# An audio tower layer on one core: the second bias in VectorE's rounding, the last group in four parts, a new order

## The chip, the cores and the metric

One core of a Trainium2 chip. The metric is the device time of one execution in microseconds. All work is on the engines of this core: TensorE (matrix products), VectorE, ScalarE, GpSimd, and SyncE, which issues most DMAs.

## What is computed

The input x is 32 sequences of 375 rows and 256 features. Three stages follow, with h0 the 8 taps of a low-pass filter:

```
h = lowpass(lowpass(x))                      # stride 2 each: 375 -> 191 -> 99 rows
n = layernorm(h)
h = h + softmax((n Wq)(n Wk)^T / 16) (n Wv)  # single head, 256 features
n = layernorm(h)
u = round256(n w1 + b1)                      # 256 -> 1024; round256: to multiples of 1/256
g = round256(piecewise_linear_gelu(u))       # 33 breakpoints on [-4, 4], 0.25 apart
out = h + round256(g w2 + b2)                # 1024 -> 256
```

Matrix products of the feed-forward part need nearly float32 accuracy, so operands are split in a high and a low part, both in a reduced format that TensorE takes in one pass.

## The kernel before, in words

**Tiling.** The 32 sequences are 8 groups of 4. The 99 rows of a sequence lie as 4 blocks of 25 lanes in a stride of 32 (token-major, 128 partitions) or as 100 packed columns (feature-major, 400 columns for a group). The two low-pass steps are one banded matrix, built at the start from the taps: GpSimd writes indices (`number_of`, `lane_offset`, `column_of`, L331 to L338), VectorE turns them into two bands by comparing and multiplying with the taps (L724 to L767), and TensorE multiplies the bands (`lowpass_matrix`, L1116).

**Feed-forward of a group k.** `up_chunk(k, c)`, c = 0 to 7, makes 128 of the 1024 features for 400 columns in PSUM (`psH`, two halves in turn) by 6 matmuls. ScalarE's `quantize(k, c)` adds b1 and rounds to an integer `kq`; the next but one chunk waits for it, since it takes the same half. Four chunks are a part (q = 0 or 1). On a part of 1,600 elements per partition VectorE and ScalarE then work in turn: `segments` (breakpoint below), `gelu_here` and `gelu_next` (gelu at both breakpoints, ScalarE), `rests`, `slopes`, `rises`, `lines` (the interpolated value as an integer), and `unquantize` (ScalarE, to `gl_h`). `remainders` is a branch on a size flag; its body is not run here. `down(k, d, q)` adds a part's 4 chunks x 2 matmuls (w2 high and low) to output half d in `psB`. After the last part a ninth pair of operands, `b2_parts` against ones, adds the bias b2 (L1254). `round_out(k, d)` on ScalarE adds a large constant to round to 1/256, `transpose_out` brings the result to token-major form in `psA`, and `finish` on VectorE takes the constant off and adds h. For the last group `transpose_columns` and `finish_columns` do this per half.

**Pipeline.** Each engine has its own instruction list in a written order: `opening`, `iteration(k)` for k = 1 to 5, `closing`. In iteration k TensorE does the up projection of group k, the attention of f = k + 1, the low-pass of n = k + 2 and the down projection of e = k - 1. Engines meet in semaphores, which each helper waits for at its start; an engine that waits holds back everything behind it on its list. In the opening, group 0 is worked in two halves of two sequences (`half_...`). `keep_busy` issues matmuls of ones whose results nobody reads.

**GpSimd** computes the inverse standard deviations (`inverse_std`: an add, and a power operation), for groups at all times.

**DMAs.** SyncE's list: taps, x of group 0 in two halves, w_qkv in two pieces, w1, x of group 1, w2, then the x of further groups as `conv_done` frees their tile, and the stores, each as `finish` is done. ScalarE issues the three small bias loads first and two of the last stores at its end (`store_last_columns`).

**Part sizes.** L255 is `size = FC // (LAST_PARTS if k.n == NG - 1 else 2)` with FC = 8 chunks: only group 7 uses `LAST_PARTS`, which is 2 before.

## Time and profile before

| | us |
|---|---|
| median of 3 runs | 269.51 (268.9 to 269.81) |
| the profiled execution, its own time | 269.81 |
| its span, first to last instruction | 268.0 |
| TensorE busy (matmul) | 248.4 (93%), 1533 instructions |
| VectorE busy | 213.4 (80%), 364 |
| ScalarE busy | 209.3 (78%), 307 |
| GpSimd busy | 41.3 (15%), 68 |
| mean granted TensorE clock | 0.986 |

The first iteration begins at 62.61 us with `values` of group 2, the next at 91.42, 119.99, 148.54 and 177.10, the closing at 205.4. The chain of work that ended last is TensorE for 74% of the span, VectorE for 10%, ScalarE for 8%. Busy shares are means over stages with different limits; durations of matmuls overlap, so in the chain a matmul of 400 columns takes 0.18 us though its own duration is 345 ns.

### The profile page before, as it was taken

How to read it: one execution, taken by the hardware profiler on the slowest of the kernel's cores; microseconds unless marked ns; L12 is line 12 of the kernel's file. 1: busy time of each engine (PE TensorE's matmuls, PEld its weight loads, DVE VectorE, ACT ScalarE, POOL GpSimd, SP SyncE). 2: the span in 40 equal slices, each digit the busy share in tenths (PEclk: the TensorE clock that was granted, in tenths of full speed). 3: DMA queues.
4: the chain of work that ended last, by engine and by line, in shares of the span. 5: the costliest groups of instructions: out<-in, count | busy, mean ns of one | idle time of the engine just before them, and what ended most of it. 6: DMA issues, size and time to landing. Idle time of an engine off the chain costs nothing.

```text
span 268.0 us, 4286 instructions
## 1 busy us (share of the span) xinstructions
PE 248.4 (93%) x1533; PEld 222.6 (83%) x1533; DVE 213.4 (80%) x364; ACT 209.3 (78%) x307; POOL 41.3 (15%) x68
## 2 busy tenths in 40 slices
PE   5899769989999999999999999999999999999781
PEld 5566339978889997999799979999799998988780
DVE  6535785388999969998699959996899798999932
ACT  1147588896899869986999699988998898788530
POOL 5040312020006000420024002400060004000000
PEclk9599999999999999999999999999999999999999
DMA  5889738100063023601190018101000200002012
GB/s 144 246 274 311 205 106 253 35 0 2 0 196 90 1 61 100 187 4 49 25 272 2 14 50 263 23 0 61 4 0 4 61 0 2 0 0 63 0 47 74
DMA packets 21530, 21.63 MB, mean 81 GB/s; under 512 B 1038, under 2 KB 21252, under 8 KB 21509
## 3 DMA queue, kind: packets, MB, share of 16 engines
q1 hardware_dynamic: 21274, 21.24, 27.9%
q8 instruction: 13, 0.21, 0.3%
q10 hardware_dynamic: 235, 0.11, 0.2%
q14 instruction: 8, 0.07, 0.1%
HBM read 18.10 MB, written 3.24 MB: 80 GB/s over the span
## 4 chain that ended last, share of the span: by engine, by line
PE 74%; DVE 10%; ACT 8%; issue 3%; DMA 1%; POOLq 1%; POOL 0%; DVEq 0%; ACTq 0%
PE psH L1161 20%; PE psB L1246 13%; PE psB L1161 7%; PE psC L1161 6%; PE psC L1215 5%; PE psA L1182 4%; PE psA L1229 4%; PE psC L1191 2%; PE psB L1191 2%; ACT gl_h L414 2%; PE psA L1261 2%; DVE g L956 1%; DVE seg L963 1%; PE psC L1222 1%; ACT kq L501 1%
## 5 line engine op out<-in xcount | busy, mean ns | idle before, releaser
L1246 PE MATMUL psB<-gl_h,w_h 128*128 128x400 f32 x128 | 45.8, 358 | 2.7 <-ACT gl_h L414 2.7
L1161 PE MATMUL psH<-x_h,w_h 128*128 128x400 f32 x128 | 46.5, 364 | 1.6 <-ACT kq L501 1.5
L1161 PE MATMUL psH<-x_h,w_l 128*128 128x400 f32 x128 | 44.1, 344 | 0.0
L1246 PE MATMUL psB<-gl_h,w_l 128*128 128x400 f32 x128 | 44.0, 344 | 0.0
L1161 PE MATMUL psH<-x_l,w_h 128*128 128x400 f32 x128 | 43.9, 343 | 0.0
L501 ACT ACTIVATE kq<-psH,b_q 128x400 int32<-128x400 f32 x64 | 37.3, 594 | 4.4 <-PE psH L1161 3.1
L367 POOL TENSOR_TENSOR vareps<-moments,eps 128x4 f32<-128x4 f32 x14 | 11.6, 831 | 161.6 <-DVE moments L887 161.6
L1161 PEld LDWEIGHTS psH<-x_h,w_h 128*128 128x128 f32 x128 | 24.0, 188 | 7.9 <-issue 5.0
L956 DVE SCALAR_TENSOR_TENSOR g<-kq,g 128x1600 f32<-128x1600 int32 x16 | 29.2, 1825 | 0.5
L963 DVE SCALAR_TENSOR_TENSOR seg<-g 128x1600 int32<-128x1600 f32 x16 | 29.0, 1814 | 0.1
L949 DVE TENSOR_TENSOR g<-g 128x1600 f32<-128x1600 f32 x16 | 29.0, 1811 | 0.0
L414 ACT ACTIVATE gl_h<-seg 128x1600 fp32r<-128x1600 int32 x16 | 24.7, 1546 | 3.4 <-DVE seg L963 3.4
L1246 PEld LDWEIGHTS psB<-gl_h,w_h 128*128 128x128 f32 x128 | 24.1, 188 | 3.7 <-ACT gl_h L414 1.8
L516 ACT ACTIVATE g<-seg,next_seg 128x1600 f32<-128x1600 int32 x16 | 25.9, 1619 | 0.0
L509 ACT ACTIVATE g<-seg 128x1600 f32<-128x1600 int32 x16 | 24.7, 1542 | 1.1 <-DVE seg L937 1.1
L1246 PEld LDWEIGHTS psB<-gl_h,w_l 128*128 128x128 f32 x128 | 24.1, 188 | 0.1
L1161 PEld LDWEIGHTS psH<-x_l,w_h 128*128 128x128 f32 x128 | 24.1, 188 | 0.0
L1161 PEld LDWEIGHTS psH<-x_h,w_l 128*128 128x128 f32 x128 | 24.0, 188 | 0.0
L937 DVE TENSOR_SCALAR seg<-kq 128x1600 int32<-128x1600 int32 x16 | 15.9, 994 | 5.4 <-ACT kq L501 5.4
L373 POOL TENSOR_TENSOR rstd<-vareps,minus_half 128x4 f32<-128x4 f32 x14 | 18.7, 1334 | 0.6
L414 ACT ACTIVATE t<-psC 128x800 f32<-128x800 f32 (+1 forms) x9 | 7.2, 797 | 12.2 <-PE psC L1161 10.9
L1161 PE MATMUL psB<-wv_h,x_h 128*100 128x256 f32 x56 | 16.2, 289 | 0.0
(154 smaller groups left out, 524.2 us busy)
## 6 DMA issues: line engine op xcount, KB each, us to landing
xs<-in_x SPq DMA_DIRECT2D x14, 512.0 KB, 5.7
xs<-in_x SPq DMA_DIRECT2D x7, 448.0 KB, 4.1
xs<-in_x SPq DMA_DIRECT2D x7, 384.0 KB, 7.4
out<-h SPq DMA_DIRECT2D x21, 100.0 KB
g<-in_L_ffn_w SPq DMA_DIRECT2D x2, 1024.0 KB, 7.5
xs<-in_x SPq DMA_DIRECT2D x4, 256.0 KB, 4.6
out<-h SPq DMA_DIRECT2D x7, 96.0 KB
seg<-in_L_attn_W_qkv SPq DMA_DIRECT2D x1, 512.0 KB, 3.8
```

The source lines that it names most:

```text
L373: nc.gpsimd.tensor_tensor(rstd[:, n, :], vareps[:, n, :], minus_half[:, :], ALU.pow).then_inc(rstd_ready[n], 1)
L414: return nc.scalar.activation(dst, src, ACT.Copy, scale=scale)
L501: nc.scalar.activation(kq[:, q, c % HALF, :], psH[:, c % 2, 0:COLS], ACT.Identity, bias=b1_q[:, c:c + 1], scale=QUANT).then_inc(k_ready, 1)
L509: nc.scalar.activation(g0[:, half, chunks, :], seg[:, half, chunks, :], ACT.Gelu, scale=1.0 / QUANT)
L516: nc.scalar.activation(g1[:, half, chunks, :], seg[:, half, chunks, :], ACT.Gelu, bias=next_seg[:, 0:1], scale=1.0 / QUANT).then_inc(gelu_ ...
L937: nc.vector.tensor_scalar(seg[:, half, chunks, :], kq[:, half, chunks, :], -SEG, None, ALU.bitwise_and).then_inc(seg_ready, 1)
L949: nc.vector.tensor_tensor(g1[:, half, chunks, :], g1[:, half, chunks, :], g0[:, half, chunks, :], ALU.subtract).then_inc(slope_done, 1)
L956: nc.vector.scalar_tensor_tensor(out=g1[:, half, chunks, :], in0=kq[:, half, chunks, :], scalar=QUANT / SEG, in1=g1[:, half, chunks, :], o ...
L963: nc.vector.scalar_tensor_tensor(out=seg[:, half, chunks, :], in0=g0[:, half, chunks, :], scalar=QUANT, in1=g1[:, half, chunks, :], op0=AL ...
L1161: last = nc.tensor.matmul(dst, lhs(a, c), rhs(b, c), start=(n == 0), stop=(n == len(terms) - 1))
L1215: last = nc.tensor.matmul(psC[:, 0, b * P:b * P + PACK], t[:, c, b * P:(b + 1) * P], x1[:, c, b * PACK:(b + 1) * PACK], start=(c == 0), st ...
L1246: nc.tensor.matmul(dst, w[:, c, d * P:(d + 1) * P], gl_h[:, c, :], start=(c == 0 and w is w2_h), stop=False)
```

## The change

1. **Second bias.** b2 is loaded with b1 in one tile `b_s` of 10 rows, transposed with it, and kept as a column per output half (`b2_q`). The bias matmul is gone, and so are the tiles and operations that made `b2_parts`. VectorE's new `round_out` adds the bias and the rounding constant in one operation, for groups 0 to 4 and 7. For groups 5 and 6 ScalarE does it in two passes, bias first, the second waiting for the first.
2. **Last group in four parts** of two chunks (`LAST_PARTS = 4`).
3. **Taps.** ScalarE copies the first half of the taps' rows, VectorE the second. The first band is compared ahead of the taps' arrival in one operation and multiplied in another; rows beyond the band are masked by GpSimd with an `affine_select`.
4. **DMAs.** The q and k weights are asked for as soon as the taps are in; the second half of x, the v weights and w1 follow one wait earlier each. The stores of groups 6 and 7 are shared between SyncE (first two blocks) and ScalarE (last two).
5. **PSUM.** Group 6's transposed output goes to `psC`, group 7's to `psH`.
6. **Order.** New lists on all engines. More and other `keep_busy` calls: 16, 3, 2, 3, 2, 2 in the opening (before: 13, 2, 2), 3, 3, 4, 5 in the closing (before: 5, 4).

```diff
-LAST_PARTS = 2
+LAST_PARTS = 4
...
             load_half(0)
+            sp.wait_ge(h0_in, 16)
+            sp.dma_start(wqkv_raw[:, 0:2 * DC, :], wqkv_v[:, 0:2 * DC, :]).then_inc(qkv_in, 16)
             sp.wait_ge(x_lead[0], 16 * BLOCKS // 2)
-            sp.dma_start(wqkv_raw[:, 0:2 * DC, :], wqkv_v[:, 0:2 * DC, :]).then_inc(qkv_in, 16)
+            load_half(1)
             sp.wait_ge(x_rest[0], 16 * BLOCKS // 2)
-            load_half(1)
+            sp.dma_start(wqkv_raw[:, 2 * DC:3 * DC, :], wqkv_v[:, 2 * DC:3 * DC, :]).then_inc(wv_in, 16)
             sp.wait_ge(qkv_in, 16)
...
+            def round_out(e, d):                       # VectorE
+                dve.wait_ge(fo_done, DC * e.n + d + 1)
+                after(dve, ot_done, e.n)
+                nc.vector.tensor_scalar(rounded_t[:, d, :].rearrange("p (k l) -> p k l", l=LANE)[:, :, 0:BLOCK],
+                                        psB[:, d, 0:COLS].rearrange("p (k l) -> p k l", l=BLOCK), b2_q[:, d:d + 1],
+                                        ROUND_Q, ALU.add, ALU.add).then_inc(q_ready, 1)
...
             def round_out(e, d):                       # ScalarE, groups 5 and 6
+                nc.scalar.activation(dst, psB[:, d, 0:COLS].rearrange("p (k l) -> p k l", l=BLOCK), ACT.Identity,
+                                     bias=b2_q[:, d:d + 1]).then_inc(biased, 1)
+                act.wait_ge(biased, DC * (e.n - NG + 3) + d + 1)
+                nc.scalar.activation(dst, dst, ACT.Identity, bias=round_q[:, 0:1]).then_inc(q_ready, 1)
...
                 if stop == FC:
-                    nc.tensor.matmul(dst, b2_parts[:, d * P:(d + 1) * P], ones[:, :],
-                                     start=False, stop=True).then_inc(fo_done, 1)
+                    last.then_inc(fo_done, 1)
...
+            nc.vector.tensor_tensor(first_placed, column_of.unsqueeze(1).broadcast_to(by_column),
+                                    number_of.unsqueeze(2).broadcast_to(by_column),
+                                    ALU.is_equal).then_inc(band_steps, 1)
             dve.wait_ge(h0_in, 16)
-            for k in range(OWN):
-                last = nc.vector.tensor_scalar(first_placed[:, k, :], column_of, number_of[:, k:k + 1],
-                                               own_taps[:, k:k + 1], ALU.is_equal, ALU.mult)
+            nc.vector.tensor_copy(own_taps[SIDE:P, :], taps[SIDE:P, OWN:TAPS]).then_inc(second_own, 1)
+            nc.vector.tensor_tensor(first_placed, first_placed, own_taps.unsqueeze(2).broadcast_to(by_column),
+                                    ALU.mult).then_inc(band_steps, 1)
```

The order of an iteration, as lists (d0 is `down(e, 0, 0)` and so on; unchanged calls are named too):

```
TensorE before: values(f) queries(f) up0 up1 scores(f) up2 low_pass(n) up3 transpose_p(f) d00 attend(f) d10 d01 d11
                up4 up5 transposes(n,0) up6 up7 transposes(f,1) transpose_out(e)
TensorE after:  values(f) queries(f) up0 up1 scores(f) low_pass(n) d00 transpose_p(f) up2 up3 attend(f) d10 d01 d11
                up4 up5 transposes(n,0) up6 up7 transpose_out(e) transposes(f,1)
ScalarE before: t v q0 unq(e,0) q1 softmax y q2 q3 p unq(e,1) here next round(e,0) normalize(n) round(e,1) q4 q5
                x1(n) q6 q7 x2(f) here next
ScalarE after:  t v unq(e,0) q0 softmax q1 y p q2 q3 unq(e,1) here normalize(n) next q4 q5 x1(n) q6 q7 x2(f) here next
VectorE before: slopes(e,1) tops rises(e,1) sums lines(e,1) segments(k,0) moments(n) residual(f) moments(f)
                slopes(k,0) rests(k,0) rises(k,0) normalize(f) x1(n) segments(k,1) x2(f) lines(k,0) finish(e) rests(k,1)
VectorE after:  slopes(e,1) tops rises(e,1) lines(e,1) moments(n) sums segments(k,0) residual(f) moments(f)
                round(e,0) rests(k,0) round(e,1) normalize(f) slopes(k,0) x1(n) segments(k,1) finish(e) x2(f)
                rises(k,0) lines(k,0) rests(k,1)
```

In the opening the second half of group 0 goes ahead of the first from the values on, `values(g1)` stands ahead of `queries(g1)` and of the first up chunk, and VectorE's `half_residual(0)` stands behind `size_up`. In the closing `finish(g5)` and `finish(g6)` stand behind the last `lines` of group 7 on VectorE, and TensorE does all up chunks of group 7 before the down projection of group 6.

## Rows read from the trace of the kernel before

**Rows 1.** Windows: length, busy PE, PEld, DVE, ACT, POOL (x count), PEclk, DMA, GB/s.

```profile
0.00:35.83 35.83, 28.61 (x142) 19.59 (x143) 21.60 (x73) 16.33 (x35) 10.44 (x30) 0.90 0.85 240
...
35.83:62.61 26.78, 24.33 (x158) 20.92 (x159) 17.25 (x40) 21.36 (x35) 3.37 (x6) 1.00 0.26 73
...
91.42:119.99 28.57, 28.57 (x188) 26.57 (x188) 24.65 (x40) 25.64 (x39) 4.83 (x6) 1.00 0.29 82
...
228.27:256.03 27.76, 25.43 (x143) 24.37 (x144) 26.90 (x19) 19.90 (x22) 0.00 (x0) 1.00 0.05 15
```

**Rows 2.** Chain of waits, second iteration: start us, us, what.

```profile
105.09 1.47 PE psB L1246 x8
...
111.20 0.18 PE psB L1254
...
116.06 2.18 PE psH L1161 x12
```

**Rows 3.** Windows of 1 us in the opening, and one in the closing.

```profile
6.00:7.00 1.00, 0.00 (x0) 0.00 (x0) 0.96 (x6) 0.00 (x0) 0.00 (x0) 1.00 0.24 55
...
7.00:8.00 1.00, 0.49 (x4) 0.49 (x4) 0.93 (x9) 0.00 (x0) 0.00 (x0) 0.91 0.67 178
...
8.00:9.00 1.00, 0.79 (x5) 0.63 (x4) 1.00 (x2) 0.36 (x3) 0.00 (x0) 0.50 0.96 340
...
14.00:15.00 1.00, 1.00 (x5) 0.55 (x3) 0.56 (x2) 0.00 (x0) 0.00 (x0) 0.68 0.70 259
...
251.00:252.00 1.00, 0.28 (x2) 0.00 (x0) 1.00 (x1) 1.00 (x2) 0.00 (x0) 1.00 0.00 0
```

**Rows 4.** Chain of waits, opening.

```profile
4.55 1.13 DVE kq L742 x4
...
7.51 1.09 PE psC L1119 x6
...
9.04 1.93 PE psA L1281 x8
...
10.98 0.97 PE psC L1114 x2
...
11.94 3.12 PE psH L1129 x8
...
15.07 1.04 PE psA L1281 x8
...
18.86 1.73 PE psB L1309 x8
```

**Rows 5.** Timeline of ScalarE, fourth iteration (begins at 148.54): start us, us, instruction.

```profile
162.90 1.56 ACT L414 ACTIVATE gl_h<-seg 128x1600 fp32r<-128x1600 int32 x1
...
171.67 1.25 ACT L501 ACTIVATE kq<-psH,b_q 128x400 int32<-128x400 f32 x2
```

**Rows 6.** Timeline of GpSimd: alone at 58.66, beside VectorE at 169.18.

```profile
58.66 1.01 POOL L373 TENSOR_TENSOR rstd<-vareps,minus_half 128x4 f32<-128x4 f32 x1
...
169.18 1.69 POOL L367 TENSOR_TENSOR vareps<-moments,eps 128x4 f32<-128x4 f32 x1 [2.06 <-DVE moments L887]
...
170.95 1.63 POOL L373 TENSOR_TENSOR rstd<-vareps,minus_half 128x4 f32<-128x4 f32 x1
```

**Rows 7.** VectorE's groups by form: shapes, count, busy us, mean ns, idle before.

```profile
L956 DVE SCALAR_TENSOR_TENSOR g<-kq,g 128x1600 f32<-128x1600 int32 x16 | 29.2, 1825 | 0.5
...
L776 DVE TENSOR_TENSOR x_l<-x,x_h 128x800 fp32r<-128x800 f32 x7 | 6.9, 993 | 0.6 <-ACT x L414 0.6
...
L776 DVE TENSOR_TENSOR x_l<-psC,x_h 128x400 fp32r<-128x400 f32 x2 | 1.1, 568 | 0.0
```

**Rows 8.** Timeline, the end, all engines.

```profile
256.03 1.54 ACT L414 ACTIVATE gl_h<-seg 128x1600 fp32r<-128x1600 int32 x1 [3.41 <-DVE seg L963]
...
262.35 2.41 SPq L288 DMA_DIRECT2D out<-h  x6
...
262.55 0.69 DVE L989 SCALAR_TENSOR_TENSOR h<-psC,h 128x512 f32<-128x512 f32 x1 [0.23 <-PE psC L1269]
```

More of the change, by code:

```diff
@@ L280, in store @@
                 sp.wait_ge(fin_ready, e.n + 1)
-                for j in range(BLOCKS):
+                for j in range(BLOCKS // 2 if e.n == NG - 2 else BLOCKS):
                     sp.dma_start(out_v[e.n, BLOCK * j:BLOCK * j + out_rows[j], :, :],
@@ L322, in _ @@
             last = Group(NG - 1)
-            store_columns(last, 0, range(BLOCKS))
-            store_columns(last, 1, range(BLOCKS // 2))
+            for d in range(DC):
+                store_columns(last, d, range(BLOCKS // 2))
             for ring in range(RING):
@@ L1030, in opening @@
                 moments_of(g1, 1, h1[:, g1.ring, :, :], h1_ready)
-                rests(g0, 0)
+                slopes(g0, 0)
                 split_x1(g2)
@@ L1243, in down, with add @@
                 pe.wait_ge(g_ready, done)
-                for c in range(first, stop):
-                    for w in (w2_h, w2_l):
-                        nc.tensor.matmul(dst, w[:, c, d * P:(d + 1) * P], gl_h[:, c, :],
-                                         start=(c == 0 and w is w2_h), stop=False)
+                terms = [(c, w) for c in range(first, stop) for w in (w2_h, w2_l)]
+                def add(c, w):
+                    return nc.tensor.matmul(dst, w[:, c, d * P:(d + 1) * P], gl_h[:, c, :],
+                                            start=((c, w) == (0, w2_h)), stop=((c, w) == (FC - 1, w2_l)))
+                for c, w in terms[:-1]:
+                    add(c, w)
                 with pe.If(large_pe[0] > 0):
@@ L1392, in opening @@
                 low_pass(g2)
-                pe.wait_ge(y_ready, 2)
-                up_chunk(g0, 0)
+                pe.wait_ge(pt_half[1], 1)
+                half_transposes(1, 1, psC)
+                half_transposes(1, 0, psC)
+                pe.wait_ge(x1_ready, 2)
+                values(g1)
                 pe.wait_ge(x2l_half[0], 1)
@@ L1439, in iteration @@
                 low_pass(n)
+                pe.wait_ge(v_ready, k.n + 2)
+                down(e, 0, 0)
+                transpose_p(f)
+                pe.wait_ge(k_ready, FC * k.n + 1)
+                up_chunk(k, 2)
                 pe.wait_ge(k_ready, FC * k.n + 2)
                 up_chunk(k, 3)
-                transpose_p(f)
-                pe.wait_ge(v_ready, k.n + 2)
-                down(e, 0, 0)
                 pe.wait_ge(y_ready, k.n + 3)
@@ L1485, in closing @@
                 up_chunk(g6, 4)
+                down(g5, 0, 0)
                 pe.wait_ge(k_ready, FC * (NG - 2) + 4)
```

389 lines of the change are left out of this document (206 added, 183 removed).

## The prediction

> **What bounds the kernel now.** I began with the busy shares by stage [rows 1]. The five iterations last 28.57 us each and TensorE is busy for all of it, while VectorE has 24.65 and ScalarE 25.64: an iteration is as long as its matmuls, and a shorter VectorE or ScalarE list gives nothing there. The opening (0 to 62.6) has 9.7 us of idle TensorE, 7.2 of it in the first 35.8, and a mean clock of 0.90 in that part. In the closing, from 228.27 to 256.03, VectorE is busy for 26.90 of 27.76 us: it is the bound there. Next I read the chain of waits for one iteration [rows 2], the clock in the first 16 us [rows 3], the chain of the opening [rows 4], and the timelines of ScalarE and GpSimd [rows 5, 6]; last the costs of VectorE's forms and the tail [rows 7, 8]. The profiled execution took 269.81 us for a span of 268.0 (1.8 around it); the median of the runs is 269.51, 0.3 lower.
>
> **Iterations: the bias matmul.** Each down projection ends with a bias matmul that takes 0.18 us of the chain [rows 2] (345 ns is its pipelined duration). Two per group, five iterations: 5 x 0.36 = 1.8 us off the path. It is a term only if nothing else takes the place. The added rounding on VectorE has 400 PSUM elements, as the 568 ns row [rows 7]: 2 x 0.57 = 1.1 us, so VectorE has 25.8 of 28.2 us; ScalarE loses 1.2 and has 24.4. Both are below TensorE, so only late hand-overs can cost. The narrowest two:
>
> (a) up_chunk(k, 6) waits for quantize(k, 4). Before, ScalarE went from the start of unquantize(e, 1) to quantize(k, 4) in 171.67 - 162.90 = 8.8 us [rows 5], two roundings included (start to start 0.48 each); now 7.8. unquantize starts after quantize(k, 3), which follows up_chunk(k, 3); down(e, 0, 0) (1.47, [rows 2]) and transpose_p (0.44) now stand before that chunk. Measured from the iteration's start unquantize thus starts at 14.4 + 1.1 = 15.5 (ScalarE was itself 0.8 behind before), and quantize(k, 4) is done at 15.5 + 7.8 + 0.5 = 23.9. up_chunk(k, 6) can start at 24.6 (116.06 in the iteration that began at 91.42 [rows 2]) less 0.36 = 24.3. Margin 0.3 to 0.4 us.
>
> (b) queries needs split_x2. transposes(f, 1) moves behind transpose_out, so it ends 0.9 later (28.1). ScalarE's x2_high takes 0.85, and on VectorE segments, finish (1.2) and split_x2 (0.99, [rows 7]) follow: done at about 2.1 us of the next iteration, needed at 2.8. Before finish stood behind it. Everything ahead on VectorE hangs on the power operation of GpSimd: in the iteration it took 1.63 us with a blocked add of 1.69 before it, alone 1.01 [rows 6]. If it is as slow as before, normalize(f) waits until 23.9 instead of 22.4 and split_x2 ends at 2.7. That is still in time, by 0.1.
>
> The Trainium skill (SBUF — State Buffer, the section on the ports) says that VectorE and GpSimd arbitrate for one port pair by an exclusive lock, which a VectorE operation with two SBUF inputs holds for its whole length. The blocked add of [rows 6] agrees. In the new order roundings from PSUM stand at that point in an iteration instead of slopes, which by this rule would free GpSimd; in the opening slopes(g0, 0) stands there instead of rests, which would block it.
>
> I take 1.8 less 0.5 (0.1 per iteration for such margins): **-1.3**; bounds -1.8 and, with both margins missed by half a us, +0.7.
>
> **Opening.** The clock was at its upper level, 2.4 GHz, until TensorE had been idle from 5.35 to 7.5 us; it then fell to 0.50 (1.2 GHz) from about 7.8 and returned at 14.7 [rows 3]. What ran in between is dear: half_low_pass(0) 1.93 us against 1.04 for its twin at the full clock; product_qk 3.12 for 8 matmuls of 256 columns against 1.73 for half_values' 8; two warming matmuls 0.97 against 0.36 [rows 4]. At the upper clock that is 0.9 + 1.4 + 0.6 = 2.9 us less, and some 0.3 for the lowpass matrix. The change shortens the idle stretch from both ends: three more warming matmuls end at 5.9, and the band is ready earlier, since the four compare-and-multiply operations (1.13, [rows 4]) become one compare ahead of the taps' arrival and one multiply of 532 elements (0.6) behind it, and one of two copies goes to ScalarE: 0.5 + 0.2 = 0.7 us, so lowpass_matrix starts at 6.9 instead of 7.5. Idle 1.0 instead of 2.2. As the 1.5 us of idle that begin at 251.3 did not lower the clock [rows 3], I take it that it holds. The new warming matmuls lie under ScalarE's copies and the arrival of x; without that cover they would cost 3 x 0.18.
>
> Against it stands the DMA: the q and k weights (0.52 MB) are now asked for at 3.7 us instead of 5.7, beside x's first half, whose last data came before 7 (55 GB/s in that us, 340 at the peak, [rows 3]). x can be up to 0.52 / 0.31 = 1.7 us later, I take 1: seen at 8.2, with the lowpass at 8.0. So half_low_pass(0) ends at 9.3 (before 10.98), product_qk at 11.5 (before 15.06), half_low_pass(1) at 12.6, if its x is there (asked for at 6.3 instead of 7.2), before 16.1. So 3.5 us early. half_values(0) no longer stands before half_transposes(0, 1), and the second half's tops come earlier; what is late next is the next group's x: 5.65 MB must have come, at 305 GB/s from 4 us on that is 22 to 22.6. second_low_pass(0) starts then instead of at 26.3 (3.7 early). From there VectorE's chain (moments, half_residual, size_up with its value_load, half_residual(0), two normalizations, split_x1) gives values(g1) at 36.6. Behind it TensorE has 19.4 us of work to the first iteration, waits 1.2 for quantize(g0, 4) behind two gelu passes as it did, and 1.5 to 2 for normalize(g1), whose GpSimd step is now slowed by slopes (1.4 us, from [rows 6]). First iteration at 59.3 instead of 62.6: **-3.3**. Bounds: -4.6 (nothing lost of the best stretch) and 0 (clock falls and x late).
>
> **Closing.** VectorE is the bound [rows 1]; shorter matmuls give nothing. Group 7's ten 1,600-element operations become twenty of 800. An 800-element one starts 0.90 after the one before (993 ns long), a full one 1.74 (1,825 ns) [rows 7]: six pairs cost 0.06 each and four cheap pairs 0.09, 0.7 in all, and four more branches 0.3. finish(g5) (1.2) goes behind the last line, and idle time (0.6 at 244.5) goes, as segments(g7, 0) no longer needs all of four chunks. With 0.2 from the start: the last lines ends at 256.0 - 1.0 = 255.0. The roundings in two passes on ScalarE (2 x 0.6, four times in place of one 0.6) lie under VectorE's chain, since ScalarE has 8 us idle there; if VectorE were not the bound they would cost 2.4.
>
> Then the tail. Before: unquantize 1.54, 18 matmuls 3.35, round_out 0.62, transposes 0.67, finish 0.69: 255.99 to 263.24, 7.2 us [rows 8]. Now unquantize is of 800 elements (0.8) and 8 matmuls follow (1.5): 51.6 on the scale where the last line is 49.3. But VectorE has finish(g5) and finish(g6) first, 2 x 1.15, to 51.6 as well; then two roundings 1.1, the second transposes and finish 0.65 + 0.9: 54.3, so 5.0 after the last line. That is -2.2, with -1.0 **-3.2**. If finish(g6) is late for transpose_out(g6), which waits for the second rounding of g6 behind unquantize(g7, 1), up to 1 us returns. Stores: six issues on SyncE took 2.41 us and ended 1.5 after the last finish [rows 8]; now at most two per column half are behind it, since ScalarE issues the others: 1.0 after it, **-0.5**; as ScalarE's two also bring the share of g6, bound 0.
>
> **Sum:** 269.8 - 1.3 - 3.3 - 3.2 - 0.5 = 261.5, less 0.3 for the median: **261.2 us**. Own range 259 to 263.5.
>
> **Rivals.**
> 1. The clock falls in the opening all the same, or x comes so late that TensorE waits. For it: the idle stretch is still 1 us with short matmuls behind it. The opening then gives 0.7 instead of 3.3: 263.8. The Trainium skill (TensorE: Matmul & The Clock Gate, part 1) says that the moment of a clock change is free of the kernel's start and differs from run to run; by that rule some runs would drop and others not.
> 2. Margins (a) and (b) are missed by 0.5 us in each iteration, or the closing's tail waits for g6: 2.5 us come back, 263.7. For it: a margin of 0.1 to 0.3. Against it: row_tops left VectorE 2.5 us of slack in every iteration before.
> 3. Slower: VectorE becomes the bound of the iterations. round_out(e, 0) and (e, 1) wait for the down projection at the head of VectorE's queue; normalize(f), slopes, split_x1, segments(k, 1), finish and split_x2 are behind them, and values and queries wait for these. Each us by which this list runs longer than I have it, beyond the first 0.7, is one us in every iteration. It decides from 2.3 us on (then 5 x 1.6 eats the 8.3); at 2.8 it gives 5 x 2.1 = 10.5 more than forecast: 271.7. Against it: 2.4 us of slack by the sums above.
> 4. Not what it says: the opening's gain is lost before the first iteration because ScalarE's gelu passes (quantize(g0, 4)) depend on something unmoved, such as w2's arrival; then 264.5.
>
> **Numbers.** Forecast 0.52, rival 1 0.15, rival 2 0.17, rival 3 0.04, rival 4 0.08, the remaining 0.04 no change. Rivals 1, 2 and 4 are all faster. Beyond 0.3% (0.8 us) faster 0.92, within 0.04, slower 0.04; 0.3% is about what a measurement of this kernel can tell. Two rivals together give 266.3, so the range is 258.3 to 266.3.
>
> **What would show it.** Right: a granted clock of 1.0 from 5 to 16 us; the first iteration's values at 59 to 60; iterations of 28.2 with TensorE busy throughout; the last lines some 5 us before the last finish. Wrong: 0.50 in the clock row after 7 us; iterations of 28.5 or more with TensorE idle before up_chunk(k, 6) or queries; VectorE waiting for TensorE at transpose_out(g6).

## The result, and the profile after

The changed kernel takes 268.08 us in the median of 20 runs (266.99 to 270.3); the kernel before, run beside it 20 times, takes 270.18 (268.9 to 271.43). The ratio is 0.9933, with a 95% interval from 0.9913 to 0.9953: 0.7% faster. Forecast were 261.2 us and a range from 258.3 to 266.3, so the direction was right and the time lies 1.8 us above the range. Medians and ratios, here and below, leave out executions more than 1.5% above the fastest of their kernel; there are two, both of the kernel with two parts.

The profiled execution of the changed kernel took 270.3 us for a span of 268.4. It is the longest of its 20 runs, which matters below: its opening is a late one. First the busy shares of the page, then the stages in windows, which answer to [rows 1].

```profile
PE 246.8 (92%) x1534; PEld 222.6 (83%) x1534; DVE 219.5 (82%) x379; ACT 205.8 (77%) x307; POOL 34.1 (13%) x68
```

```profile
0.00:36.62 36.62, 29.70 (x159) 21.36 (x159) 19.64 (x61) 17.27 (x38) 8.85 (x28) 0.95 0.84 235
36.62:65.03 28.41, 23.95 (x152) 20.22 (x153) 19.13 (x47) 20.35 (x34) 5.85 (x8) 1.00 0.24 68
...
93.45:121.65 28.20, 28.20 (x186) 26.35 (x186) 25.80 (x43) 24.57 (x35) 3.22 (x6) 1.00 0.29 83
229.09:256.00 26.91, 26.51 (x152) 25.62 (x153) 26.87 (x29) 24.10 (x32) 0.00 (x0) 1.00 0.00 1
256.00:268.40 12.40, 3.73 (x22) 2.96 (x20) 4.18 (x6) 0.16 (x1) 0.00 (x0) 0.81 0.37 98
```

The iteration is 28.20 us where it was 28.57, and TensorE is busy for all of it, though VectorE now has 25.80 where it had 24.65. In the closing VectorE is busy for 26.87 of 26.91 us, where it was 26.90 of 27.76: it is still the bound there, up to the last `lines`. The last row is new: 12.4 us in which TensorE works 3.73 and VectorE 4.18, while the DMA engines are 37% busy with 98 GB/s, which are 1.2 MB. Next rows of the chain of waits: the opening, which answers to [rows 4], two operations of GpSimd (on which there is an experiment), and one row of the end.

```profile
7.53 6.40 DMA xs<-in_x
...
14.06 1.63 PE psA L1321 x8
...
59.04 1.69 POOL vareps L368
60.81 1.64 POOL rstd L374
...
255.53 2.94 PE psB L1282 x16
```

TensorE waits for the second half of group 0's x (the DMA row) until 14.06. `half_low_pass(1)` (L1321) then takes 1.63 us, where its twin in the same profile's clock of 1.00 takes about 1.1. The windows of 1 us, which answer to [rows 3], say why:

```profile
3.00:4.00 1.00, 1.00 (x5) 0.99 (x4) 0.00 (x0) 0.22 (x1) 1.00 (x2) 1.00 0.71 85
8.00:9.00 1.00, 1.00 (x10) 0.16 (x8) 0.00 (x0) 0.00 (x0) 0.00 (x0) 1.00 1.12 320
11.00:12.00 1.00, 0.49 (x3) 0.08 (x1) 0.00 (x0) 0.48 (x1) 0.91 (x2) 1.00 1.14 250
...
13.00:14.00 1.00, 0.00 (x0) 0.00 (x0) 0.05 (x1) 0.00 (x0) 0.00 (x0) 1.00 1.03 375
14.00:15.00 1.00, 0.94 (x8) 0.19 (x8) 0.00 (x0) 0.00 (x0) 0.00 (x0) 0.72 1.02 406
15.00:16.00 1.00, 1.00 (x5) 0.38 (x2) 0.00 (x0) 0.27 (x1) 0.00 (x0) 0.50 0.24 94
```

At 8 us the clock stands at 1.00, where it was 0.50 before: that fall is gone. But from about 11.5 to 14.06 TensorE has nothing, and at 14.4 the clock falls to 0.50 (1.2 GHz) here (the 0.72 of the window from 14 to 15 is a mean of both levels). Last the timeline of the end, which answers to [rows 8]; L999 and L1008 are `finish`, L280 and L286 the stores on SyncE, L602 and L608 those on ScalarE.

```profile
255.17 1.22 DVE L999 SCALAR_TENSOR_TENSOR h<-psA,h 128x1024 f32<-128x1024 f32 x1
...
256.31 1.22 DVE L999 SCALAR_TENSOR_TENSOR h<-psC,h 128x1024 f32<-128x1024 f32 x1
256.42 4.21 SPq L280 DMA_DIRECT2D out<-h  x6
...
257.56 0.73 ACTq L602 DMA_DIRECT2D out<-h  x2
...
257.76 1.37 DVE L992 TENSOR_SCALAR rounded_t<-psB,b_q 128x400 f32<-128x400 f32 x2 [0.23 <-PE psB L1282]
...
259.14 1.49 DVE L1008 SCALAR_TENSOR_TENSOR h<-psH,h 128x512 f32<-128x512 f32 x2
...
259.87 3.79 ACTq L608 DMA_DIRECT2D out<-h  x4
260.67 3.73 SPq L286 DMA_DIRECT2D out<-h  x4
```

The last `finish` ends at 260.63, and 7.8 us of span follow. Before, it ended at 263.24, and 4.8 followed. The stores of group 5 are now issued from 256.42 on, in the same stretch as those of groups 6 and 7. Before, group 5's four stores went out far from the end, 0.44 us each:

```profile
242.75 1.75 SPq L282 DMA_DIRECT2D out<-h  x4
```

### The profile page after: what moved, and what is told of

Read it like the earlier page. It is cut to its first block, busy times and chain, and to the rows that moved or that the text cites. A ratio compares the mean times of both kernels' runs of the same rounds, so it can differ in the third digit from the quotient of the medians.

```text
span 268.4 us, 4322 instructions
## 1 busy us (share of the span) xinstructions
PE 246.8 (92%) x1534; PEld 222.6 (83%) x1534; DVE 219.5 (82%) x379; ACT 205.8 (77%) x307; POOL 34.1 (13%) x68
## 4 chain that ended last, share of the span: by engine, by line
PE 78%; DVE 7%; DMA 4%; POOL 2%; ACT 2%; issue 2%; SPq 1%; POOLq 1%; DVEq 0%; ACTq 0%
PE psH L1196 21%; PE psB L1282 17%; PE psB L1196 8%; PE psC L1196 6%; PE psC L1250 5%; PE psA L1264 5%; DMA xs<-in_x 4%; PE psA L1217 3%; PE psC L1226 2%; PE psA L1301 2%; PE psB L1226 2%; DVE stats L892 2%; POOL vareps L368 1%; PE psC L1257 1%; PE psC L1340 1%
## 5 line engine op out<-in xcount | busy, mean ns | idle before, releaser
L974 DVE SCALAR_TENSOR_TENSOR seg<-g 128x1600 int32<-128x1600 f32 (+1 forms) x18 | 29.5, 1637 | 0.4
L967 DVE SCALAR_TENSOR_TENSOR g<-kq,g 128x1600 f32<-128x1600 int32 (+1 forms) x18 | 29.4, 1633 | 0.0
L960 DVE TENSOR_TENSOR g<-g 128x1600 f32<-128x1600 f32 (+1 forms) x18 | 29.3, 1627 | 0.0
L368 POOL TENSOR_TENSOR vareps<-moments,eps 128x4 f32<-128x4 f32 x14 | 5.8, 413 | 174.4 <-DVE moments L898 174.4
L522 ACT ACTIVATE g<-seg,next_seg 128x1600 f32<-128x1600 int32 (+1 forms) x18 | 26.6, 1476 | 0.0
L415 ACT ACTIVATE gl_h<-seg 128x1600 fp32r<-128x1600 int32 (+1 forms) x18 | 24.8, 1384 | 1.5 <-DVE seg L974 1.5
L515 ACT ACTIVATE g<-seg 128x1600 f32<-128x1600 int32 (+1 forms) x18 | 25.0, 1388 | 0.1
L948 DVE TENSOR_SCALAR seg<-kq 128x1600 int32<-128x1600 int32 (+1 forms) x18 | 16.2, 898 | 4.2 <-ACT kq L507 4.0
L374 POOL TENSOR_TENSOR rstd<-vareps,minus_half 128x4 f32<-128x4 f32 x14 | 17.8, 1272 | 0.5
L954 DVE TENSOR_SCALAR kq<-kq 128x1600 int32<-128x1600 int32 (+1 forms) x18 | 16.0, 891 | 0.0
```

Source lines behind the costliest of these rows:

```text
L374: nc.gpsimd.tensor_tensor(rstd[:, n, :], vareps[:, n, :], minus_half[:, :], ALU.pow).then_inc(rstd_ready[n], 1)
L415: return nc.scalar.activation(dst, src, ACT.Copy, scale=scale)
L515: nc.scalar.activation(g0[:, half, chunks, :], seg[:, half, chunks, :], ACT.Gelu, scale=1.0 / QUANT)
L522: nc.scalar.activation(g1[:, half, chunks, :], seg[:, half, chunks, :], ACT.Gelu, bias=next_seg[:, 0:1], scale=1.0 / QUANT).then_inc(gelu_ ...
L948: nc.vector.tensor_scalar(seg[:, half, chunks, :], kq[:, half, chunks, :], -SEG, None, ALU.bitwise_and).then_inc(seg_ready, 1)
L954: nc.vector.tensor_scalar(kq[:, half, chunks, :], kq[:, half, chunks, :], SEG - 1, None, ALU.bitwise_and).then_inc(rest_done, 1)
```

## Experiments

The kernel before ran beside each group of experiments, with a median of 269.8 to 269.9. Times are medians, ratios are to the kernel before.

### The changed kernel again

The first question was what in the profile above is the kernel and what is that execution.

> The changed kernel again, as the base of the others on this chip, and for a second profile. If the late half of x and the clock that fell at 14.7 us are how it always runs, the first iteration begins again at 65 us and the span is 268. If the profiled execution was an unlucky one (its 270.3 was the longest of 20, median 268.1), the half_low_pass(1) starts before 13 us, the clock stays at its upper level and the first iteration begins 2 us earlier.

268.11 us (266.88 to 268.81, 6 runs), ratio 0.9913 [0.9882, 0.9945]; the profiled execution took 266.88 for a span of 265.0. The chain of waits of its opening:

```profile
7.01 5.03 DMA xs<-in_x
...
12.17 1.10 PE psA L1321 x8
...
14.75 8.15 DMA xs<-in_x
...
23.03 2.13 PE psH L1206 x16
...
37.76 3.03 PE psB L1196 x24
...
61.69 1.39 PE psB L1196 x10
```

The second half of x is there at 12.17, TensorE's clock stays at 1.00, and the first iteration begins at 61.69. Against 65.03 this is 3.3 us, of which the span shows 3.4; all other stages are equal within 0.1. So two executions of one kernel differ by 3.3 us in the opening: 1.9 us by the arrival of x, and the rest, 1.4 us, with the clock that fell behind it. The difference begins before TensorE has any data:

```profile
3.00:4.00 1.00, 1.00 (x5) 0.99 (x4) 0.00 (x0) 0.23 (x1) 1.00 (x2) 1.00 0.79 199
```

From 3 to 4 us the DMA engines move 199 GB/s here and 85 in the first profile. The first half's lead is seen at 5.62 instead of 6.14, and with that SyncE asks for the second half. The thirteen profiles with the new order of loads fall in two kinds. In nine, this one among them, the window from 3 to 4 us shows 199 to 225 GB/s, the second half is asked for at 5.56 to 5.63 and seen at 12.15 to 12.52 (in two at 13.20 and 13.28, one of them behind eight added matmuls). In the four others it shows 85 to 97 GB/s, and the second half is asked for at 6.14 to 6.21; three of them see it at 13.02 to 14.06, and in the fourth, which has the old lists of compute, TensorE comes to it at 13.76 without a wait. The arrivals of the two kinds overlap (13.28 and 13.02). What did not vary is the clock ahead of x: with the new lists of compute it is 1.00 up to 14 us in all twelve profiles, with the old lists it fell at 7.8 and 9.0 us.

Stage by stage in us, where the span counts from its start and the closing from the beginning of its first matmuls in the chain of waits (205.65 before) to the end of the last `finish`:

| | before | changed, first profile | changed, second profile | difference to before, second | forecast |
|---|---|---|---|---|---|
| first iteration begins | 62.61 | 65.03 | 61.69 | -0.9 | -3.3 |
| five iterations | 143.04 | 141.22 | 141.22 | -1.8 | -1.3 |
| closing to the last `finish` | 57.6 | 54.4 | 54.35 | -3.2 | -3.2 |
| after the last `finish` | 4.8 | 7.8 | 7.7 | +2.9 | -0.5 |
| span | 268.0 | 268.4 | 265.0 | -3.0 | -8.3 |

Two terms missed: the opening, and what follows the last `finish`. The others are within 0.5. The second profile is the fastest of its six runs, so its column is a good execution and not the middle one.

### The loads of the opening

Is x late because w1, 1 MB, is now asked for before the second half of x has landed?

```diff
             sp.wait_ge(qkv_in, 16)
+            sp.wait_ge(x_lead[1], 16 * BLOCKS // 2)
             sp.dma_start(w1_raw...
```

> One wait put back: w1 (1 MB) is asked for only when the first two blocks of x's second half are in. Theory L (loads compete): half_low_pass(1) started at 14.06 because w1, asked for at 9.5 us, took its share of the DMA beside x. Then it starts by 12.5, TensorE is idle less than 1.5 us, the clock does not fall, and the first iteration begins at 62.5 or earlier: 2 to 3 us faster than the changed kernel. Rival (bytes): the DMA is full from 4 to 25 us whatever the order, so what x gains w1 and the next group's x lose, and the first iteration begins within 0.5 us of the changed kernel's.

268.21 us (267.32 to 269.98, 8 runs), ratio 0.9936 [0.9907, 0.9966]. x is seen at 12.46 and the first iteration begins at 61.98. Holding w1 back brings nothing: what w1 took is not what x lacks. The same question from the other side is the order of loads alone, put into the kernel before:

```diff
             load_half(0)
+            sp.wait_ge(h0_in, 16)
+            sp.dma_start(wqkv_raw[:, 0:2 * DC, :], ...).then_inc(qkv_in, 16)
             sp.wait_ge(x_lead[0], 16 * BLOCKS // 2)
-            sp.dma_start(wqkv_raw[:, 0:2 * DC, :], ...).then_inc(qkv_in, 16)
+            load_half(1)
...
```

The second half of x, v's weights and w1 come one wait earlier likewise.

> The kernel before with only the changed order of SyncE's loads. If the loads bring the opening forward by themselves, half_low_pass(1) starts 1 us or more before 15.0 and the time falls by 0.5 to 2 us. Rival: in the kernel before half_low_pass(1) stands behind product_qk at the lower clock and not behind x; the loads change nothing before 15 us, x of group 1 still waits for half_low_pass(1), and the time stays within 0.5 us of before; or w1 beside x's second half delays it past 15 and the time rises by up to 1 us.

271.06 us (268.5 to 271.79, 12 runs), ratio 1.0022 [0.9996, 1.0049]. No gain is to be seen. Rows of its chain of waits, and its granted clock in 40 slices of 6.7 us:

```profile
13.76 1.04 PE psA L1281 x8
...
24.96 1.90 PE psH L1171 x16
...
37.53 2.94 PE psA L1182 x16
40.48 1.28 PE psH L1161 x6
```

```profile
PEclk9799979999999999999999999999999999999997
```

The same in the kernel before:

```profile
38.38 1.85 PE psA L1182 x16
40.23 1.29 PE psH L1161 x6
```

```profile
PEclk9599999999999999999999999999999999999999
```

`half_low_pass(1)` is 1.3 us earlier than in [rows 4], and `second_low_pass` too (24.96 against 26.27). But no load brought this: from the lowpass matrix (7.56, before 7.51) to 13.76 TensorE has no wait for a DMA in either chain. Its matmuls took less, 0.79 against 1.09 us for the matrix, 1.79 against 1.93 for `half_low_pass(0)` and 2.22 against 3.12 for `product_qk`, as the clock stood at 0.50 only from 9.0 to 12.4 us, where it did from 7.8 to 14.6 before. And it is lost again by the clock: from 36.3 to 39.7 us (the second 7 of its row) it stands at 0.50 once more, the 16 matmuls of the row at 37.53 take 2.94 us instead of 1.85, and at 40.48 the kernel is 0.25 us behind the one before, as it still is at the first iteration (62.87 against 62.61). TensorE had paused for 0.89, 1.28 and 0.87 us ahead of this fall, and for 0.89, 1.30 and 0.85 us in the same places before, where the clock stayed at 1.00. So this profile says nothing on what the loads alone would give under an even clock, and nothing for or against rival 4 in the old order. For the new order rival 4 does not hold: in two experiments below a shorter step in the middle of the opening moves the first iteration.

### The stores: two queues, or a bunch?

Three things could make 7.8 us out of 4.8: the sharing of the stores between SyncE and ScalarE, the later place of `finish(g5)` and `finish(g6)`, or the bytes of the last group alone. First the split of before, all else as changed:

```diff
-                for j in range(BLOCKS // 2 if e.n == NG - 2 else BLOCKS):
+                for j in range(BLOCKS):
...
-            for d in range(DC):
-                store_columns(last, d, range(BLOCKS // 2))
+            store_columns(last, 0, range(BLOCKS))
+            store_columns(last, 1, range(BLOCKS // 2))
...
```

ScalarE has `store_last_columns` of before in place of `store_last_blocks`.

> The changed kernel with the stores of groups 6 and 7 split between the queues as before (SyncE all of group 6, ScalarE two of the last). Theory S (two queues slow each other): issues took 0.93 us each while both queues issued, 0.40 before; with the old split they take 0.4 and the end comes 1 to 2 us earlier. Rival (bunching): eight whole-width stores wait behind finish(g5) and finish(g6) at 256.4, and it is their number, not their queue, that makes issues slow; then SyncE's longer list ends later and the span grows by 0 to 1.5 us.

268.49 us (267.35 to 270.33, 12 runs), ratio 0.9927 [0.9898, 0.9957]. The last `finish` ends at 260.54 and 7.9 us follow. Its x came at 14.06 and its clock fell too, from 15.5 on, so its stages compare with those of the first profile: 260.63 and 7.8. The SyncE queue in its timeline:

```profile
256.32 4.91 SPq L280 DMA_DIRECT2D out<-h  x8
261.27 4.14 SPq L286 DMA_DIRECT2D out<-h  x6
```

The split is not the cause; 14 issues on SyncE and 2 on ScalarE give the same end as 10 and 6, though the issues themselves are shorter (0.61 and 0.69 us each on SyncE instead of 0.70 and 0.93). The Trainium skill (DMA: Bandwidth & Descriptors, the section "Issuing engines are not separate DMA queues") says that DMAs of all issuing engines run on the same 16 DMA engines and interleave. This case is in line with it: 7.9 and 7.8 us. Next the place of `finish(g5)`, with the new split kept. It goes back ahead of the end of VectorE's list:

```diff
                 lines(g7, 1)
+                finish(g5)
                 slopes(g7, 3)
...
                 remainders(g7, 2)
-                finish(g5)
                 remainders(g7, 3)
```

> The changed kernel with finish(g5) on VectorE right behind lines(g7, 1) instead of behind the last lines. Rival (bunching): its four stores leave some 4 us before those of group 6, the later issues take 0.4 to 0.5 us, and the end comes 1 to 2 us earlier, while the last finish stays where it is, as VectorE has the same work in the same stretch. Theory S alone: the stores' issues beside ScalarE's stay at 0.9 us, and the end comes at most 0.5 us earlier.

265.53 us (264.83 to 267.85, 6 runs), ratio 0.9826 [0.9785, 0.9868]. The timeline of its SyncE queue:

```profile
248.98 6.90 SPq L280 DMA_DIRECT2D out<-h  x6
258.17 1.60 SPq L286 DMA_DIRECT2D out<-h  x4
```

Group 5's four stores go out at 248.98 (the row's 6.90 us reach over a pause to group 6's two). SyncE's last four now take 1.60 us instead of 3.73, 0.40 instead of 0.93 each, since nothing is queued in front of them, and 4.8 us of span follow the last `finish`, as before the change. The price is 0.6 us: the closing takes 55.0 us to the last `finish` instead of 54.4. VectorE's last `lines` ends 1.1 us later, but behind it there was room, as VectorE had waited for TensorE there (the 0.23 us at 257.76). It is worth 2.6 us in the median. So it is the bunch, 1.2 MB at 99 to 159 GB/s in the first profile's windows of 1 us from 258 to 267, that made the end longer.

### GpSimd held up by VectorE

Everything from here on has `finish(g5)` early. In the opening `slopes(g0, 0)`, which reads two SBUF operands, stood where GpSimd has to compute the inverse deviations of group 1: 1.69 and 1.64 us in the chain above. Here it changes places with `rests(g0, 0)`, which reads one. VectorE's timeline in the second profile of the changed kernel, where GpSimd's two operations begin at 55.73 and 57.49:

```profile
55.57 1.79 DVE L960 TENSOR_TENSOR g<-g 128x1600 f32<-128x1600 f32 x1
57.27 0.98 DVE L793 TENSOR_TENSOR x_l<-x,x_h 128x800 fp32r<-128x800 f32 x1
```

The first is `slopes`, the second `split_x1(g2)`, which has two SBUF operands too. The exchange:

```diff
-                slopes(g0, 0)
+                rests(g0, 0)
                 split_x1(g2)
                 normalize(g1)
                 segments(g0, 1)
-                rests(g0, 0)
+                slopes(g0, 0)
                 split_x2(g1)
```

> The kernel with finish(g5) early, and in VectorE's opening rests(g0, 0) in slopes' place behind moments_of(g1, 1), slopes behind segments(g0, 1). Theory P (GpSimd blocked by slopes): between the moments and the standard deviation GpSimd then needs about 2.0 us instead of 3.5, and the stretch from values(g1) to the first iteration is 22.7 us instead of 23.9: 1.0 to 1.3 us faster than with finish(g5) early alone (265.5, so 264.3). Rival: slopes is only moved, and split_x2(g1) or the first iteration's VectorE list gets late by as much; then the first iteration takes 29.5 instead of 28.4 and the time stays within 0.3.

264.19 us (263.8 to 265.2, 6 runs), ratio 0.979 [0.9758, 0.9822]. GpSimd's timeline:

```profile
56.08 0.85 POOL L368 TENSOR_TENSOR vareps<-moments,eps 128x4 f32<-128x4 f32 x1 [13.53 <-DVE moments L898]
57.01 1.01 POOL L374 TENSOR_TENSOR rstd<-vareps,minus_half 128x4 f32<-128x4 f32 x1
```

The two operations take 1.86 us instead of 3.33. The stretch from `values(g1)` to the first iteration is 22.8 us (38.12 to 60.96) instead of 23.9, and the median is 1.3 lower than without the exchange. The two intervals overlap, so it is the trace that carries this. The Trainium skill (SBUF — State Buffer, the section "SBUF: two separate sides") calls the port pair that the two engines share an exclusive lock; the rows agree. The add takes 0.85 us beside `rests` and 1.69 beside `slopes`. The power operation takes 1.01 us here, where it begins ahead of `split_x1` (57.52), and 1.64 where it begins 0.2 us behind it.

### Keeping TensorE busy while x comes

If the clock falls only when x is late, eight warming matmuls ahead of `half_low_pass(1)` cost something in an execution with an early x and save more in one with a late x.

```diff
                 product_qk()
+                keep_busy(psB[:, 0, 0:COLS], 8)
                 half_low_pass(1)
```

> The kernel with finish(g5) early, and 8 more warming matmuls (1.45 us at the upper clock) between product_qk and half_low_pass(1), where TensorE waited 0.7 to 2.6 us for x. Theory K (the clock makes the spread): the clock stays at its upper level in all executions, so the slow ones (up to 267.9) vanish, while the fast ones lose up to 0.7, as the matmuls end at about 13 and x comes at 12.2: median within 0.5 of 265.5, spread under 1.5 us. Rival (x's arrival makes the spread, the clock does not): the spread stays 3 us and the median rises by 0.3 to 0.7.

265.85 us (265.31 to 266.26, 6 runs), ratio 0.9844 [0.9814, 0.9874]. Its chain of waits:

```profile
11.77 1.45 PE psB L1149 x8
13.21 1.08 PE psA L1321 x8
```

The low-pass begins 0.7 to 1.0 later than with an early x, and the runs lie within 1.0 us where they lay within 3.0 without these matmuls. The median is 0.3 higher. This does not show that the clock made the spread: the 3.0 us hang on one run of 267.85, and the kernel of the section above, which has no such matmuls either, lies within 1.4 us. Six runs each are too few, and no profile of a late x with these matmuls was taken.

### The bias matmul

```diff
-                    last.then_inc(fo_done, 1)
+                    nc.tensor.matmul(dst, zeros[:, :], ones[:, :], start=False, stop=True).then_inc(fo_done, 1)
```

A ninth pair of zeros against ones stands again where the bias stood, all else as changed.

> The changed kernel with the ninth pair of operands of each down projection put back (a tile of zeros against ones, so the result is the same; the bias stays in the rounding). Theory B (an iteration is as long as its matmuls): iterations of 28.56 instead of 28.20, TensorE busy throughout, and 1.8 us in five; in the closing, which is VectorE's, nothing until the last one (0.18): 2.0 us slower than the changed kernel, 270. Rival (hand-overs bound the iterations): less than 0.3 us per iteration, the total within 0.8.

269.92 us (269.22 to 271.66, 12 runs), ratio 1.0006 [0.9984, 1.0029]: 1.8 us more than without. Its windows of an iteration:

```profile
91.03:119.59 28.56, 28.56 (x189) 26.70 (x188) 25.82 (x43) 24.69 (x35) 3.21 (x6) 1.00 0.30 82
```

28.56 us, TensorE busy throughout: two matmuls of 0.18 each, five times. This is the iterations' whole gain, 1.8 us, and with it gone the change as a whole is worth nothing.

### Four parts against two

The next four start from the kernel with both moves (264.19). Here the last group goes back to two parts of four chunks, and its lists with it; the stores stay spread.

```diff
-LAST_PARTS = 4
+LAST_PARTS = 2
...
```

The closing lists of TensorE, VectorE and ScalarE name parts 0 and 1 in an order for two.

> The fastest kernel so far (finish(g5) early, rests ahead of slopes in the opening; 264.2) with the last group in two parts again, its lists of the closing as before but with the bias in the rounding and finish(g6) behind the last lines. Theory Q (the quarter parts pay in the tail): from the last lines to the last finish 5.0 becomes 6.5 to 7 us (unquantize 1.54 instead of 0.87, 16 matmuls of 2.9 us instead of 8), while VectorE saves 0.7 for ten fewer operations: 0.8 to 1.5 us slower, 265.0 to 265.7. Rival: VectorE's list sets everything, the ten operations cost as much as the tail gains: within 0.4.

268.4 us (267.19 to 270.62, 6 runs), ratio 0.9946 [0.9909, 0.9982]: 4.2 more, where 0.8 to 1.5 was expected. In its profile x came at 13.02, the x of group 2 at 36.09 with TensorE idle for 2.0 us ahead of it, the clock stood at 0.50 from 36.3 to 39.7, and the first iteration began at 63.36; the edit touches nothing there. But the closing to the last `finish` is 59.05 us instead of 55.0. VectorE's timeline:

```profile
242.26 1.83 DVE L954 TENSOR_TENSOR g<-g 128x1600 f32<-128x1600 f32 x1 [1.34 <-ACT g L522]
244.66 0.99 DVE L942 TENSOR_SCALAR seg<-kq 128x1600 int32<-128x1600 int32 x1 [0.57 <-ACT kq L507]
...
254.85 1.82 DVE L968 SCALAR_TENSOR_TENSOR seg<-g 128x1600 int32<-128x1600 f32 x1
...
260.06 0.64 DVE L986 TENSOR_SCALAR rounded_t<-psB,b_q 128x400 f32<-128x400 f32 x1 [2.12 <-PE psB L1264]
```

VectorE waits 1.34 us for gelu's second pass and 0.57 for the last chunks of a half. The last `lines` (the row at 254.85) ends 52.1 us after the closing's start instead of 50.1, and from there to the last `finish` it is 7.0 us instead of 4.9. So the four parts give 4 us in the closing: half behind the last `lines`, as in the prediction, and half as waits of VectorE that the shorter pieces remove. The lists for two parts are mine and may not be the best, so 4 us is what this pair shows and not a bound.

### The split of the stores, once they are spread

The diff is that of the earlier stores experiment, on the kernel with both moves.

> The fastest kernel so far with the old split of the stores: SyncE issues all four of group 6 and six of group 7's eight, ScalarE two. Theory W (bytes still to be written set the tail; the queue does not matter): with group 5's stores gone early the tail is 4.8 to 5.0 us here too, and the time within 0.3 of 264.2. Theory S2 (the second queue helps once the stores are not bunched): SyncE's six column issues of 0.4 us end 1.5 us after the last finish instead of 1.0, the time 0.4 to 0.6 more.

264.52 us (264.19 to 265.58, 6 runs), ratio 0.9807 [0.9779, 0.9835], 0.3 above 264.19. The last issues in its timeline:

```profile
256.62 2.99 SPq L286 DMA_DIRECT2D out<-h  x6
```

They end 2.2 us after the last `finish` (257.39), and 5.3 us of span follow it instead of 4.8. That is what theory S2 expects. It is not shown, as the same stretch varies by as much for no such reason: the last experiment has shared stores and 5.5. Bunched, sharing the stores was worth nothing; spread, it is worth 0.5 us at most.

### A register read on VectorE

`activation_size` reads a size flag into a register; VectorE then stands still before `half_residual(0)`. The read moves behind `half_x2(0)`:

```diff
-                large_dve[0] = activation_size()
...
                 half_x2(0)
+                large_dve[0] = activation_size()
                 moments_of(g2, 0, ...
```

> The fastest kernel so far with the read of the size flag (value_load, 0.9 to 1.1 us in which VectorE does nothing) moved from ahead of half_residual(0) to behind half_x2(0). Theory V (from the second low-pass on VectorE's chain sets values(g1)): values(g1) and all behind it 0.9 us earlier, the flag's read falls into VectorE's idle 5.6 us ahead of row_tops: 263.3. Rival: x of group 2 (DMA) or transposes(g1, 0), which wait for ScalarE's normalize, hold low_pass(g2) where it is: under 0.3.

**262.96 us** (262.8 to 264.39, 6 runs), ratio 0.9748 [0.972, 0.9775]: the fastest of all. VectorE's timeline at `half_residual(0)`, in this kernel and in the one it starts from:

```profile
32.34 0.85 DVE L832 SCALAR_TENSOR_TENSOR h<-psA,rinv,y 128x256 f32<-128x256 f32 x2
```

```profile
33.23 0.88 DVE L832 SCALAR_TENSOR_TENSOR h<-psA,rinv,y 128x256 f32<-128x256 f32 x2 [1.02 <-issue]
```

The wait of 1.02 us ("issue", which is the read) is gone. `values(g1)` begins at 37.38 instead of 38.12, the first iteration at 60.07 instead of 60.96, and the median is 1.2 lower. Here too the intervals overlap, and the trace carries the verdict: ahead of the read (the batch statistics of y, 26.81 against 26.59) this profile is 0.2 us behind the other, at the first iteration 0.9 ahead. Of the 1.02 us only 0.7 reach `values(g1)`, as the chain there now waits for the x of group 2 until 34.30: the next DMA in line.

### The rounding of groups 5 and 6 on VectorE

```diff
                 rises(g6, 0)
+                round_out(g5, 0)
                 split_x2(g7)
...
                 slopes(g6, 1)
+                round_out(g5, 1)
...
                 finish(g5)
+                round_out(g6, 0)
...
                 rests(g7, 3)
+                round_out(g6, 1)
                 lines(g7, 2)
```

This is VectorE's list; the same four calls leave ScalarE's.

> The fastest kernel so far with groups 5 and 6 rounded on VectorE in one operation, as all the others, not in two ScalarE passes. The prediction had the two passes hidden, as VectorE bounds the closing. If so, four operations of 0.57 us more on VectorE's list cost 1.5 to 2.3 us: 265.7 to 266.5. Rival: ScalarE's 4.8 us of roundings are themselves on the path (quantize of group 7 behind them), and moving them off gains as much as VectorE loses: within 0.5.

266.88 us (266.47 to 269.71, 7 runs), ratio 0.9901 [0.9866, 0.9937]. One of the four in VectorE's timeline:

```profile
251.82 0.62 DVE L988 TENSOR_SCALAR rounded_t<-psB,b_q 128x400 f32<-128x400 f32 x1
```

That is 2.7 us more, above the 1.5 to 2.3 expected. The closing to the last `finish` is 57.2 us instead of 55.0, four times 0.55; another 0.7 stands behind the last `finish` (5.5 us of span instead of 4.8), for which I have no reason. The two passes on ScalarE are hidden; one pass on VectorE is not.

## Why the prediction was off, step by step

**Iterations, -1.3 with bounds -1.8 and +0.7: measured -1.8.** The mechanism and its size were right (28.20 us, two matmuls of 0.18, shown by putting them back). The allowance of 0.5 for narrow hand-overs was not used: TensorE is busy in every us, so rivals 2 and 3 did not come. VectorE's list grew to 25.80 of 28.20, where I had 25.8.

**Closing, -3.2: measured -3.2.** The last `finish` ends 54.35 us after the closing's start, 54.3 were forecast. Against before, the last `lines` ends 1.35 us earlier (1.0 forecast) and from there to the last `finish` it is 5.4 us instead of 7.2 (5.0 forecast, less 2.2). The 0.4 over the forecast is TensorE: the text had 8 matmuls behind `unquantize`, but 16 of them (2.94 us, the row at 255.53) stood behind `transpose_out(g6)`, and VectorE waited 0.23 us for them. What the four parts are worth was under-read all the same: against two parts in the new order they gave 2.1 us in the tail and 2 us of waits ahead of it, where I had counted 0.6 of idle time. VectorE's bound and the free passes on ScalarE held (2.2 us when moved to VectorE). I worked out `finish(g5)` as 1.2 us on VectorE's list and no more, and this is where the next step failed.

**Stores, -0.5 with bound 0: measured +2.9. This is the main step that failed.** The text counted the issues "behind" the last `finish`, two per column half, at the rate of [rows 8], 0.40 us each. It did not follow what was moved with `finish(g5)`: its four stores waited for it at 242.75 before, and now leave at 256.42. So 16 stores and 1.2 MB meet in the last 12 us. The queue of SyncE is still busy with six of them until 260.63, when the last half is ready, and each of the last costs 0.93 us instead of 0.40. Moving `finish(g5)` back gives 4.8 us behind the last `finish` instead of 7.7 and 2.6 us in the median, net of the 0.6 that it costs VectorE. 3.4 us of the gap between forecast and result are from this step.

**Opening, -3.3 with bounds -4.6 and 0: measured -0.9 in a good execution, +2.4 in the first profiled one.** In three experiments with the same opening and an early x it is -0.6, -0.3 and +0.1 (first iteration at 61.98, 62.29 and 62.70). The first half of the mechanism was right: the clock stayed up from 7 to 11.5, where it had been 0.50 [rows 3], in all twelve profiles with the new lists, and `product_qk` was done by 11.5, as forecast. Which of the changes there keeps it up (more warming matmuls, the earlier band) is not separated. What was mis-sized:
- x's second half. I had "12.6, if its x is there" as the end of `half_low_pass(1)`. It was not there: 12.17 to 12.5 in most profiles, 13.0 to 14.06 in others. The end is at 13.3, 0.7 late. Holding w1 back changed nothing.
- x of group 1. "22 to 22.6" came from 305 GB/s; `second_low_pass(0)` began at 23.03, 0.7 over the middle of that, and at 24.16 in the profile whose first iteration began at 62.70: this arrival has a spread of its own.
- What is behind it. From there to `values(g1)` it took 14.7 us where I had 14.3, and from `values(g1)` to the first iteration 23.9 where I had 22.7. GpSimd's two blocked operations are in both numbers (the prediction had their 1.4 us of loss, and 1.1 come back when `slopes` moves). Part of what I lacked are longer pieces of matmul in a new order, `values` 3.03 us in the chain where it was 2.82, one of two up chunks 1.17 where it was 1.10; the rest of this 1.2 us I have not traced to single instructions.

In all, the opening of the good execution is 2.4 us short of the forecast.

**The late x (rival 1).** It stood at 0.15 and gives 263.8, as if it were the only thing to go wrong. It occurs in part of the executions, the profiled one among them, and then costs 3.3 us: 1.9 of waiting against the early arrival, and the rest as matmuls at 1.2 GHz. At this place the clock fell behind pauses of 2.6 and 2.5 us, and not behind 0.7 to 1.8 us; the 1.5 us of the closing [rows 3] did not lower it either. But the length of a pause does not decide alone: with the new loads in the kernel before the clock fell at 36.3 us behind pauses of 0.9 to 1.3 us. I had looked for an idle stretch only at the lowpass matrix, where the change shortens it, and not at the next place where TensorE waits for a DMA.

**The median.** I took 0.3 off the profiled time. But 266.88, where the changed kernel's second profile lies, is the lowest of its six runs, 1.2 below their median of 268.1. So: 3.4 from the stores, 2.4 from the opening, less 0.5 from the iterations, 1.2 by which the median lies over that profile, and 0.3 from my correction are 6.8 of the 6.9 us between 261.2 and 268.1. Of the 1.2 no profile shows the cause; late x of the second half or of group 1, and a clock that falls, are what the other profiles offer.

The direction was safe and the range too narrow, because "bound 0" for the stores was no bound: it priced the last issues and not the queue in front of them. With group 5's `finish`, `slopes` and the register read each in another place the same change reaches 262.96 us, 1.8 above the forecast.

**Still open:** what makes the DMA engines move 85 or 199 GB/s in their fourth us. The profiles show it before x is there, and the slow kind came with the old and the new lists of compute alike. How many of the timed runs without a profile are of the one kind or the other is not shown.

## What to carry to other kernels

When an operation is moved for the sake of its engine, follow its DMAs as well: a store that left in the shade of other work may come out in a bunch behind the last result, where it costs its bytes and its slower issues. For each wait that you remove, ask which DMA is late next, and give that arrival a spread of its own, taken from several executions; a profile shows one. On an engine that bounds a stage, an order of smaller pieces may be worth more by the waits between engines that it removes than by the shorter tail that it was counted for.

## What the runs showed of the hardware

- An issue of a store takes 0.37 to 0.50 us with the stores spread. In the bunch of 16 it takes 0.70 (256.42), 0.93 and 0.95 us with both queues in use, on SyncE as on ScalarE (whose first two still take 0.37), and 0.61 and 0.69 us with nearly all on SyncE; the end comes no earlier for it (7.9 against 7.8 us).
- The output leaves at 99 to 159 GB/s at the end, with the DMA engines 33 to 65% busy; loads in the opening ran at 244 to 406 GB/s from 4 to 15 us (first profile).
- A power operation of 4 elements on GpSimd takes 1.01 us or 1.64, and the add before it 0.85 or 1.69, by whether a VectorE operation with two SBUF operands is under way when it begins.
- Reading one flag into a register costs VectorE 1.02 us of standing still where nothing covers it.
- The DMA engines start at one of two paces, 199 to 225 or 85 to 97 GB/s in the fourth us, and x's second half is seen at 12.15 to 13.28 or at 13.02 to 14.06.
- TensorE's clock fell at 36.3 us behind pauses of 0.89, 1.28 and 0.87 us in one kernel and stayed up behind 0.89, 1.30 and 0.85 us in the same places of another.
